# A split wait for weights, a reordered prologue and spread-out zero rows ahead of a bidirectional state-space scan

**Profile.** The page is one execution under the profiler, slowest core; times in us unless marked ns, Lnnn a source line. Parts: engine busy times, 40 slices in busy tenths (PEclk is TensorE's granted clock), DMA queues, the critical chain, the costliest instruction groups (busy, mean ns, idle before and its releaser), DMA issues.

```text
span 1341.0 us, 17175 instructions
## 1 busy us (share of the span) xinstructions
PE 1010.6 (75%) x6058; PEld 760.6 (57%) x6058; DVE 1056.7 (79%) x1418; ACT 866.8 (65%) x1504; POOL 949.5 (71%) x511
## 2 busy tenths in 40 slices
PE   3789898898898898898898887626273544886472
PEld 1366676676676676676676676526171324666462
DVE  6199998998998998999989989988127998565611
ACT  0799988998998988988988987432122322432130
POOL 2299998998898898898988998966544232234633
PEclk9799999999999899899999988855596776888676
DMA  5723322323323323223323323330213000000114
GB/s 151 232 72 104 89 79 87 87 85 86 89 79 85 87 79 89 84 76 89 87 73 91 87 75 113 85 125 29 68 35 85 1 0 0 0 1 15 42 56 141
DMA packets 76566, 101.92 MB, mean 76 GB/s; under 512 B 7256, under 2 KB 40920, under 8 KB 76096
## 3 DMA queue, kind: packets, MB, share of 16 engines
q1 hardware_dynamic: 73408, 94.46, 24.5%
q0 software_dynamic: 3072, 6.36, 1.4%
HBM read 85.49 MB, written 15.30 MB: 75 GB/s over the span
## 4 chain that ended last, share of the span: by engine, by line
DVE 38%; PE 32%; issue 15%; POOL 7%; ACT 5%; DMA 2%; SPq 1%; POOLq 0%; DVEq 0%; ACTq 0%
DVE r L1289 14%; DVE PS L1284 7%; PE PS L637 5%; PE PS L614 5%; PE PS L673 4%; PE PS L683 3%; DVE rows_out L552 3%; POOL dispatched L403 3%; DVE stats L535 2%; PE PS L687 2%; PE PS L393 2%; PE PS L632 2%; DVE work L1370 2%; PE PS L382 2%; PE PS L1212 2%
## 5 line engine op out<-in xcount | busy, mean ns | idle before, releaser
L966 POOL TENSOR_TENSOR wi<-r,work 128x1024 f32<-128x1024 f32 x256 | 602.7, 2368 | 86.7 <-DVE r L1289 77.4
L1289 DVE TENSOR_TENSOR_SCAN r<-wo,PS 128x1024 f32<-128x1024 f32 x256 | 576.5, 2280 | 24.7 <-PE PS L614 20.2
L637 PEld LDWEIGHTS PS<-ident,wi 128*128 128x128 f32 x2048 | 242.3, 144 | 85.0 <-issue 73.5
L637 PE MATMUL PS<-ident,wi 128*128 128x128 f32 x2048 | 275.3, 279 | 3.9 <-POOL wi L966 3.9
L815 ACT ACTIVATE work<-work,bT 128x256 f32<-128x256 f32 x508 | 215.2, 496 | 0.3
L799 ACT ACTIVATE wo<-work,acols 128x510 f32<-128x510 f32 x256 | 168.2, 710 | 9.0 <-DVE r L1289 6.5
L614 PE MATMUL PS<-ident,work 128*128 128x128 f32 x1016 | 141.4, 285 | 38.8 <-DVE r L1289 38.8
L799 ACT ACTIVATE wo<-x,acols 128x510 f32<-128x510 f32 x256 | 167.3, 709 | 0.7 <-DVE r L1289 0.6
L614 PEld LDWEIGHTS PS<-ident,work 128*128 128x128 f32 x1016 | 118.9, 146 | 48.7 <-DVE r L1289 48.7
L546 POOL TENSOR_TENSOR rstd<-var,minus_half 128x8 f32<-128x8 f32 (+1 forms) x24 | 54.9, 2292 | 101.7 <-DVE var L541 101.6
L673 PE MATMUL PS<-xT,w_misc 128*128 128x512 f32 x256 | 122.4, 604 | 2.2 <-ACT xT L572 1.7
(11 more groups left out here) (189 smaller groups left out, 1729.7 us busy)
## 6 DMA issues: line engine op xcount, KB each, us to landing
work<-c_rows SPq DMA_DIRECT2D x256, 256.0 KB, 3.2
x<-x_in SPq DMA_DIRECT2D x8, 512.0 KB, 5.4
combined<-wi SPq DMA_DIRECT2D x4, 1024.0 KB, 10.2
r<-combined SPq DMA_DIRECT2D x8, 512.0 KB, 6.1
dispatched<-wi SPq DMA_DIRECT2D x2, 1040.0 KB, 7.4
work<-dispatched SPq DMA_DIRECT2D x8, 260.0 KB, 3.6
wi<-wi_in SPq DMA_DIRECT2D x1, 2048.0 KB, 8.4
wo<-wo_in SPq DMA_DIRECT2D x1, 2048.0 KB, 12.8
```

Source lines behind the costliest of these rows:

```text
L637: last = nc.tensor.matmul(y4[:, i, h, :], hC[:, s % RING, UT * h + P * i:UT * h + P * i + P], ident[:], start=False, stop=(n == STATE - 1 ...
L966: nc.gpsimd.tensor_tensor(halves_of(hC[:, s % RING]), halves_of(hs[:, s % RING]), Cs[:, s % C_RING, :].rearrange("p (h t) -> p h t", h=1). ...
L1289: nc.vector.tensor_tensor_scan(hs[:, s % RING, way], dA[:, s % RING, way], flat(X[s % 2])[:, way], 0.0, ALU.mult, ALU.add).then_inc(sem("m ...
```

**Old kernel.**

| what | before |
|---|---|
| median of 3 runs | 1335.64 us (1332.81 to 1336.29) |
| the profiled execution, its own time and its span | 1342.85 us, 1341.0 us |
| VectorE busy | 1056.7 us, 79% of the span |
| TensorE matmul busy | 1010.6 us, 75% |
| scans on VectorE (256) | 576.5 us, 2280 ns each |
| C products on GpSimd (256) | 602.7 us, 2368 ns each |
| stores of zero rows | 6, of 1024 or 1040 KB |
| unit 1's Silu: table load, function | 1.28 us, 1.06 us |
| unit 0's xp matmuls | 2.13 us |

**Reference program.**

```
xn = layernorm(x)                                   # also run on flip(xn)
xi, z = split(xn @ in_proj.T)                       # 256 + 256 features
xc = silu(conv_b + sum_k shift(xi, k) * conv_w[:, k])        # 4 taps
dbl = xc @ x_proj.T                                 # 8 for dt, 16 for B, 16 for C
dt = softplus(dbl[:8] @ dt_proj.T + dt_proj_b)
dA = exp(dt * -exp(A_log));   dBu = (dt * xc) * B
h_t = dA_t * h_(t-1) + dBu_t;  y_t = sum_n h_t[n] * C_t[n]   # 16 states n
y = (y + xc * D) * silu(z);    out = y @ out_proj.T
```

**Modification.** TensorE, ScalarE and VectorE first wait for four transfers (inproj, convw, ident, cols) that are issued behind quarter 0 of x, and for the other eleven later. VectorE multiplies the convolution weights before it turns to x's quarters 1 to 3, and makes diagD behind them; the Exp of `acols` stands behind unit 0's Silu. VectorE makes the first dt and du. In `PROLOGUE` bT and duT of unit 0 stand ahead of the convolution of unit 1, and so do the inputs of steps 0 and 1. `slots` has memory of its own, and its six stores are issued at step 4 of units 1 to 6. The diff, cut:

```diff
 PROLOGUE = [("conv", 0, 0), ("conv", 0, 1), ("z", 0, 0), ("z", 0, 1), ("xp", 0, 0), ("dt", 0, 0), ("dt", 0, 1),
-            ("conv", 1, 0), ("conv", 1, 1), ("z", 1, 0), ("z", 1, 1), ("bT", 0, 0), ("duT", 0, 0), ("duT", 0, 1)]
+            ("bT", 0, 0), ("duT", 0, 0), ("duT", 0, 1), ("conv", 1, 0), ("conv", 1, 1), ("z", 1, 0), ("z", 1, 1)]
...
-        slots = wi_flat[:, 0:STILES * ROW].rearrange("p (s d) -> p s d", s=STILES)
+        slots = sb("slots", [P, STILES, ROW])
...
         @block.sync
-            for q in range(QUARTERS):
+            sp.dma_start(x[:, 0:TQ, :], x_dram[0]).then_inc(sem("x_in0"), 16)
+            for dst, src in ((inproj, inproj_in), (convw, conv_in.partition_broadcast(P)), (ident[:], ident_in),
+                             (cols[:], cols_in)):
+                sp.dma_start(dst, src).then_inc(sem("setup_first"), 16)
+            for q in range(1, QUARTERS):
                 sp.dma_start(x[:, TQ * q:TQ * q + TQ, :], x_dram[q]).then_inc(sem(f"x_in{q}"), 16)
...
             for s in range(NSTEP):
                 u, k = divmod(s, STATE)
                 sp_c(sp, s)
+                if k == 4 and 1 <= u <= len(empty):
+                    if u == 1:
+                        sp.wait_ge(sem("slots_made"), 1)
+                    dst, src = empty[u - 1]
+                    sp.dma_start(dst, src).then_inc(sem("slots_empty"), 16)
...
         @block.gpsimd
+            for i in range(4):
+                pool_split(pool, 0, i)
             pool.wait_ge(sem("setup_in"), 16 * SETUP)
             pool.wait_ge(sem("rows_zero"), 1)
             nc.gpsimd.tensor_copy(slots[:, :, D], route[:, EXPERTS + 2 * TILES:]).then_inc(sem("slots_made"), 1)
-            for i in range(4):
-                pool_split(pool, 0, i)
-            pool_dt(pool, 0)
-            pool_du(pool, 0)
-            pool.wait_ge(sem("slots_empty"), 16 * 6)
...
         @block.scalar
-            act.wait_ge(sem("setup_in"), 16 * SETUP)
+            act.wait_ge(sem("setup_first"), 16 * SETUP_FIRST)
             act.wait_ge(sem("pads_zero"), 1)
             act_turn(act, "t0", 1.0, 0.0, 0, (0, 1))
-            flat_a = acols[:].rearrange("p r h n -> p (r h n)")
-            nc.scalar.activation(flat_a, flat_a, ACT.Exp).then_inc(sem("a_exp"), 1)
-            act.wait_ge(sem("a_neg"), 1)
-            act.wait_ge(sem("m_zero"), 1)
             for task in PROLOGUE:
-                if task == ("bT", 0, 0):
+                if task == ("duT", 0, 0):
+                    act.wait_ge(sem("a_neg"), 1)
+                    act.wait_ge(sem("m_zero"), 1)
                     for s in range(AHEAD):
                         act_decay(act, s)
-                    act_silu(act, 1)
                 if task[0] != "z":
                     act_bank(act, task)
                 if task == ("conv", 0, 1):
                     act_silu(act, 0)
+                    act.wait_ge(sem("setup_in"), 16 * SETUP)
+                    flat_a = acols[:].rearrange("p r h n -> p (r h n)")
+                    nc.scalar.activation(flat_a, flat_a, ACT.Exp).then_inc(sem("a_exp"), 1)
                 if task == ("dt", 0, 1):
                     act_softplus(act, 0)
+            act_silu(act, 1)
...
         @block.tensor
             for task in PROLOGUE:
+                if task == ("xp", 0, 0):
+                    pe.wait_ge(sem("setup_in"), 16 * SETUP)
+                if task == ("conv", 1, 0):
+                    pe_input(pe, 0)
+                    pe_input(pe, 1)
...
         @block.vector
+            dve.wait_ge(sem("m_sp"), 1)
+            nc.vector.tensor_tensor(dt[0], dt[0], du[0], ALU.add).then_inc(sem("m_dt"), 1)
+            dve.wait_ge(sem("m_dt"), 1)
+            nc.vector.tensor_tensor(du[0], dt[0], xc[0], ALU.mult).then_inc(sem("m_du"), 1)
```

More of the change, by code:

```diff
@@ L233, in layer @@
         out_dram = out.rearrange("b t d -> (b t) d").rearrange("(q t p) d -> q p t d", q=QUARTERS, p=P)
-        SETUP = 15
+        SETUP_FIRST, SETUP = 4, 11
         block = ctx.enter_context(nc.Block())
@@ L887, in _ @@
             for dst, src in (
[L888 to L893, removed]
+                (xproj[:, 0], xproj_in[:, 0]), (xproj[:, 1], xproj_in[:, 1]), (dtproj, dtproj_in),
+                (acols[:], alog_in), (sel[:], sel_in[:, 0:STATE, :]),
+                (outproj[:, 0], outproj_in[:, 0]), (outproj[:, 1], outproj_in[:, 1]),
+                (tri[:], tri_in), (route[:], route_in), (gateT[:], gate_in), (rows[:], rows_in.partition_broadcast(P)),
             ):
                 sp.dma_start(dst, src).then_inc(s, 16)
-            sp.wait_ge(sem("slots_made"), 1)
+            empty = []
             for f in range(2):
-                sp.dma_start(dispatched[f][0:SLOTS, :].rearrange("(e p i) d -> p e i d", e=EXPERTS, i=SE),
-                             slots.rearrange("p (e i) d -> p e i d", e=EXPERTS)).then_inc(
-                    sem("slots_empty"), 16)
+                empty.append((dispatched[f][0:SLOTS, :].rearrange("(e p i) d -> p e i d", e=EXPERTS, i=SE),
+                              slots[:].rearrange("p (e i) d -> p e i d", e=EXPERTS)))
                 for i in range(2):
-                    sp.dma_start(combined[f][SLOTS * (i + 1):SLOTS * (i + 2), :].rearrange("(s p) d -> p s d", p=P),
-                                 slots[:, :, 0:D]).then_inc(sem("slots_empty"), 16)
+                    empty.append((combined[f][SLOTS * (i + 1):SLOTS * (i + 2), :].rearrange("(s p) d -> p s d", p=P),
+                                  slots[:, :, 0:D]))
             sp_c_row(sp, 0)
@@ L940, in _ @@
             nc.gpsimd.memset(xT[:, :, PAD + T:TP], 0.0).then_inc(sem("pads_zero"), 1)
-            nc.gpsimd.memset(slots, 0.0).then_inc(sem("rows_zero"), 1)
+            nc.gpsimd.memset(slots[:], 0.0).then_inc(sem("rows_zero"), 1)
             for q in range(QUARTERS):
@@ L986, in _ @@
                 pool_rstd(pool, "n1", q, 0)
+            pool.wait_ge(sem("slots_empty"), 16 * 6)
             for f in range(2):
@@ L1125, in _ @@
         def _(pe):
-            pe.wait_ge(sem("setup_in"), 16 * SETUP)
+            pe.wait_ge(sem("setup_first"), 16 * SETUP_FIRST)
             pe_turn(pe, "t0", r, "n0_out", 0, (0, 1))
@@ L1131, in _ @@
             for task in PROLOGUE:
+                if task == ("xp", 0, 0):
[3 more added lines that the diff above has]
+                    pe_input(pe, 1)
                 for part in range({"conv": TAPS, "xp": HALVES}[task[0]] if task[0] in ("conv", "xp") else 1):
                     pe_bank(pe, task, part)
+            pe.wait_ge(sem("m_weights"), 2)
             for s in range(NSTEP):
                 u, k = divmod(s, STATE)
-                if s == 0:
-                    pe_input(pe, 0)
-                if s + 1 < NSTEP:
+                if 1 <= s and s + 1 < NSTEP:
                     pe_input(pe, s + 1)
@@ L1253, in _ @@
                     dve_stats(dve, link, "n0", x, i)
[L1254 to L1257, removed]
+                if i == 0:
+                    dve_apply(dve, "n0", x, r, 0, 0)
+                    dve.wait_ge(sem("setup_first"), 16 * SETUP_FIRST)
                     for rev in range(2):
@@ L1261, in _ @@
                         last = nc.vector.tensor_tensor(convw[:, rev], convw[:, rev], w1, ALU.mult)
[L1262 to L1265, removed]
                     last.then_inc(sem("m_weights"), 1)
-            dve.wait_ge(sem("n0_out"), QUARTERS)
+                if i >= 2:
+                    dve_apply(dve, "n0", x, tokn, i - 1, 0)
             for v in dA4:
@@ L1270, in _ @@
             last.then_inc(sem("m_zero"), 1)
+            for rev in range(2):
+                for h in range(HALVES):
+                    last = nc.vector.tensor_scalar(diagD[:, rev, h, :], ident[:], col(f"D_{'fb'[rev]}{h}"), None,
+                                                   ALU.mult)
+            last.then_inc(sem("m_weights"), 1)
             dve.wait_ge(sem("a_exp"), 1)
```

**Predicted.** VectorE scans almost without a gap, so the scan's start counts: wins of together 19 us put the first product at about 43.5 us; less a 6 to 8 us gap, net about 12, giving 1323.5 us, 8 in 10 between 1314 and 1331.

**Effect.** New time over old: 0.9883, so faster.

| | before | after |
|---|---|---|
| median | 1335.97 us | 1321.74 us |
| range | 1332.81 to 1336.66 (4 runs) | 1320.96 to 1322.54 (4 runs) |
| ratio, 95% interval | | 0.9883 [0.9842, 0.9924] |
| profiled execution, its span | 1342.85, 1341.0 us | 1322.54, 1320.7 us |

What follows compares the result with a forecast made beforehand.

Steps and rivals of the forecast that it cites:

- The split wait starts the convolution 8 us earlier, at about 15.6 us: Prologue: waiting only for about 2.1 MB, the transposes go at about 12 us and the convolution at about 15.6; 8 us won.
- the first weights land at about 11.5 us: Start of the prologue: about 2.1 MB takes 8.5 us at 246 GB/s plus a start of some 3 us.
- ScalarE reads the convolution without waiting for the negated A: Unit 0's prologue: dropping ScalarE's 10.83 us wait for VectorE's acols wins about 2 us more.
- dt and du on VectorE win 2.2 us: Unit 0's prologue: dt and du take 1.23 us each on VectorE instead of 2.35 on GpSimd, winning 2.2 us.
- duT right behind du wins 6.8 us at the first product: TensorE's prologue: duT transposes started 6.8 us after du, behind unit 1's convolution, z and Silu; now they follow du.
- A gap of 6 to 8 us before the third product gives part back: Third scan step: its input stands behind some 13 us of unit 1's work; two scan steps cover 7; more at low clock.
- The zero rows' stores hide when spread over six units: Scan: C rows are fetched up to six steps ahead, so stores should hide; fully exposed 26 us, 1349.5 us; slower 0.03.

**Why the prediction was right.**

The forecast was 1323.5 us, a gain of 12, and 1321.74 us was measured, a gain of 14.2. What was to happen: the first convolution, and all behind it up to the scan, starts earlier; a gap ahead of the third scan step gives part of it back. That is what happened. The main cause is the split wait: with all weights awaited together again, and the rest of the change kept, 4.5 of the 12.5 us by which the scan is ahead at its unit 8 were left. The terms, one by one ("products" are VectorE's products of du and B, which feed the scan):

- **The split wait starts the convolution 8 us earlier, at about 15.6 us: right in time, by luck in its reason.** It started at 15.42 instead of 23.64. With all weights awaited together again the scan's third product came 7.9 us later and its last one 7.8 us later, and the kernel took 1330.63 us beside 1333.73 for the kernel before. But the forecast let the first weights land at about 11.5 us (2.1 MB at 246 GB/s, and some 3 us of start). They had landed by 9.3 (the last was issued at 2.77 and none took more than 6.5 us); that rate is a mean from 0 us on, which holds the start already. VectorE multiplied them at 11.56 because it normalised quarter 0 of x first, until 11.65. The two times happen to be the same.
- **ScalarE reads the convolution without waiting for the negated A: right, 2 us forecast.** The softplus of unit 0 ended at 36.66 instead of 47.50, 10.8 us earlier, of which 8.2 are the convolution's start. Of the other 2.6, the stretch from the convolution's end to the end of Silu gives 1.7 (3.15 us instead of 4.87), and the convolution itself 0.75, since it took 9.00 us instead of 9.75.
- **dt and du on VectorE win 2.2 us: right for the first step.** From the softplus to du it now takes 2.5 us instead of 4.9. With both back on GpSimd the first product was 2.2 us later, but the third 4.5 and the last 3.3, since in that execution TensorE ran unit 1's xp (its product with x_proj) at a lower granted clock, 3.47 us instead of 1.93, in front of the third step's input. Whether moving dt and du brings that clock is not shown.
- **duT right behind du wins 6.8 us at the first product: right.** From du to the first product it took 10.3 us before and 3.0 now, 7.3 less. In all, the first product was forecast at 43.5 us and came at 42.15.
- **A gap of 6 to 8 us before the third product gives part back: right in size, too narrow in its cause.** It was 6.97 us, and 13.4 of the 20.5 us were left. The forecast named TensorE's queue, where unit 1's convolution and xp stand ahead of that step's input. With xp moved behind the input the gap fell to 3.54 us, but the next scan waited 2.54 us for ScalarE's decay, and of the 3.4 us won at the third product, counted from the first, 0.8 were left at the fourth and none at unit 1. Two queues end at almost the same time there.
- **The zero rows' stores hide when spread over six units: right, and their removal from the front was worth more than the forecast gave it, which was nothing.** Spread out they never made GpSimd wait for a C row in the scan. Before the change they cost nothing in front of it either: GpSimd's first product, at 66.30 us, waited for VectorE's first scan. With the scan starting at 43 us they would have. Put back ahead of the C rows they kept GpSimd waiting 26.3 us and the last product came 5.4 us later. That term is missing from the sum, though the sum holds, because the stores did move. (The six stores are 6.32 MB; the forecast's 6.36 changes nothing.)

The order of the prologue was worth little: with it alone put back the first product came 11.8 us later, the first of unit 8 3.8 and the last 2.9 us, and the kernel took 1322.46 us in four executions, which is not told apart from the changed kernel. Of the 14.2 us by the medians the traces account for 12.0 to 12.5 as a lead at the starts of units 1 to 4, 7 and 8 of the scan (10.8 at units 5 and 6); the remaining 2 are less than executions of one kernel differ by (below), and are not traced to a cause.

The parts do not add up one by one. Put back singly, order, dt and du, split wait and stores cost 3.8, 3.5, 8.0 and 6.3 us at the first product of unit 8, 21.6 together, against a lead of 12.5: the stores only matter once the other parts have moved the scan forward. The split wait alone, with the other three put back, shows it from the other side: it took 1326.15 us beside 1334.88 for the kernel before (interval of the ratio 0.9911 to 1.0003), and the third product led by 8.2 us; but GpSimd then waited 20.0 us for the first C row behind the stores, and from unit 3 to unit 7 the lead was 4.5 us.

**What to carry to other kernels.**

Split a wait for many loads by who needs which, put the first user's loads at the head of the queue, and check that no later wait ends at the old time: here the 7.9 us reached the end undiminished because all that followed hung on the convolution. The head of the queue alone, with one common wait, moved the convolution by 0.5 us. Then look what the new start waits for: here it was no transfer any more but VectorE's normalisation, so still earlier weights would not have helped as the engines' lists stand. When a pipeline's start is pulled forward by reordering, read the gain a few steps in, not at the first: work that is pushed behind the start returns as a gap, and taking one queue out of it may only show the next one. What is harmless in front of a late start, such as bulk stores ahead of small loads in one DMA queue, has to move before an earlier start can pay in full: left in front, they took back 3.7 of the 8.2 us.

**What was not expected of the hardware.**

In the middle of a scan that keeps TensorE busy (614 of 675 us between 125 and 800 us before), its granted clock still falls to the lower level at the starts of some units, and not at the same ones in each execution. In the profiled execution of before, the xp matmuls in unit 8 ran at 0.50 granted clock, just behind 1.96 us in which TensorE had idled, and took 3.62 us; in that of after, behind the same 1.96 us of idle time, the clock was 1.00 and the matmuls took 1.88 us. That unit took 2.9 us longer, and 7.5 of the 20.3 us between the two profiled spans (1341.0 and 1320.7) come from units 8 to 15; the xp matmuls of units 10 and 14 show the same pair, 3.62 and 1.88 us. Whole executions show it too: of 25 executions of the kernel before, the two at a mean granted clock of 0.859 took 1347.6 and 1349.0 us, the eight at 0.873 and 0.874 took 1330.2 to 1333.3. The page TensorE: Matmul & The Clock Gate of the Trainium skill (section "Part 1: The HAM clock gate (the "warmup" mystery)") says that the array's clock has two levels, 1.2 and 2.4 GHz, and that how many matmuls of one kernel run at the lower one at its start differs from run to run. The 0.50 and 1.00 of these rows agree with the two levels, and the difference between executions shows here in mid-scan too.
